# Scores and positions as pairs of 64-row products, with gathered queries and new instruction orders

## The chip, the cores and the metric

The kernel runs on all eight cores of one Trainium2 chip. Each core computes eight of the 64 batch elements and no core talks to another. The metric is the device time of the slowest core in microseconds.

## What is computed

Two attention layers follow each other on a batch of 64, with 128 queries and 77 context keys. Only what the change touches is shown; everything is in float32.

```
# layer 0: 16 query heads of 64, 4 key/value heads, rope, then a gated MLP
scores = einsum('bhqd,bhkd->bhqk', q, k) / sqrt(64)
probs  = softmax(scores + mask);  attn = einsum('bhqk,bhkd->bhqd', probs, v)
x1     = residual + attn @ Wo;    x1 = x1 + mlp(rmsnorm(x1))
# layer 1: 16 heads of 64, relative positions and segments, then LayerNorm, MLP, LayerNorm
ac = einsum('bqnd,bcnd->bnqc', q + content_bias, k)
bd = rel_shift(einsum('bqnd,brnd->bnqr', q + position_bias, r))
ef = where(segment, segment term 1, segment term 0)
probs = softmax((ac + bd + ef) / sqrt(64));  attn = einsum('bnqc,bcnd->bqnd', probs, v)
```

## The kernel before

Every engine has one list of calls, written out by hand at the end of its block; an engine works its list off in that order, and semaphores tie the lists together. The batch element is called f (or b, or m). Layer 0 of element f+1 runs between the parts of element f. Layer 1 of the first element begins when layer 0 of the last one ends, so the program has a layer-0 part, a part in which positions are computed for four elements at once, and a layer-1 part.

A pair of heads fills the 128 partitions: channel d of the even head stands on rows 0 to 63, that of the odd head on rows 64 to 127. Three products have 64 channels as their contraction:

- `scores0(f, k)` (L373), layer 0: four products for each of two halves k. The stationary operand is QT0, 128 rows by 128 queries. The moving operand is KT0, 154 columns: 77 with the upper head's rows set to zero, 77 with the lower's. Zeros make one 128-row product give both heads.
- `scores1(f, k)` (L463), layer 1: the same with KT1. Its stationary operand is read from QT1, which holds four elements interleaved (`QT1[f // GB][:, 4 * k + i, :, f % GB]`, GB = 4), so neighbouring queries of one element lie 16 bytes apart.
- `positions(n, banks)` (L443): the stationary operand is a block of QT1 with its four elements together (128 neighbouring values), the moving one is 2 x 108 columns of RB, again with zeros in one half. n runs from 0 to 15: 0 to 7 for the first four elements, 8 to 15 for the others.

The zero halves are written when the operands leave PSUM, with two instructions where one would do for a copy, each scaled by a column of ones and zeros (`head_of`): `evict_k` (L1042), `evict_keys` (L1091) and ScalarE's `relative_positions` (L1104), and VectorE's `relative_positions` (L1642).

One product of the kernel already has 64 rows: `position_biases` (L329), four products in each of four calls, lower half of the rows and upper half in turn into two PSUM banks. Two products have 64 output columns: `weigh_values0` (L387) and `weigh_values1` (L479).

Behind scores come VectorE's addition out of PSUM (`mask` L1509, `add_scores` L1671), `row_max` (L1515), ScalarE's `exps` (L1071), VectorE's `sums` (L1520, L1522) and `weigh` (L1527), TensorE's `transpose_probs` (L380), ScalarE's `evict_probs` (L1027), then the products with the values. The layer-1 queries are written into QT1 by VectorE's `evict_q1` (L1652). Positions leave PSUM in halves, one by ScalarE (L1127) and one by VectorE (L1659), into the two buffers `ev`; SyncE stores each pair of calls to DRAM with four transfers (`store_positions`, L234), and loads them back skewed for each element (`load_positions`, L242). GpSimd adds the mask table to them (`masked_positions`, L2136), VectorE adds the segment term (`add_positions`, L1665), and `add_scores` waits for that.

Of the kernel before, what the change touches and what calls it, by code (L numbers as in the profile page):

```python
# [12 lines left out]
ALU = mybir.AluOpType  # L13
# [13 lines left out]
JW = J + 2  # L27
# [80 lines left out]
def build(nc, d, out):  # L108
    with ExitStack() as ctx:
# [28 lines left out]
        head_of = sb("head_of", [128, 2])  # L138
        KT1 = sb("KT1", [128, CC, KB, 2, C])
# [17 lines left out]
        QT0, KT0 = sb("QT0", [128, CC, S]), sb("KT0", [128, 2, 2, C])  # L157
# [12 lines left out]
        se0_of = sb("se0_of", [128, 2, CC])  # L170
        dseB = sb("dseB", [128, CC, 2])
        RB, PB = sb("RB", [128, CC, 2, J]), part(QT1b, CC * H + NH * D, [CC, JW])
# [5 lines left out]
        X1, VA1 = [QT0[:, p, :] for p in range(2)], [x[0:C, :].rearrange("c (n d) -> c n d", d=D) for x in (QE, QB)]  # L178
        DS, MX1, RS1 = sb("DS", [128, NH]), sb("MX1", [128, NH]), sb("RS1", [128, NH])
# [17 lines left out]
        g = sems("pr", "head_ready small_ready zeroed r_ready rb_out pb_out pb_cols dseb_ready w_ready w_out dw_ready dw_out wc_out w_stored w_skewed "  # L197
                       "wm_ready qw_scaled vw_high vw_split key_ready key_out seg_ready nm_ready")
        e = sems("l1", "q_ready q_out bd_ready bd_out_act bd_out_dve dd_ready ds_ready t_seg bd_masked t_ready v_ready v_out "
# [103 lines left out]
        def _(pe):  # L303
# [79 lines left out]
            def weigh_values0(m, k):  # L383
                pe.wait_ge(a["kv_out"], m + 1)
                pe.wait_ge(a["pt_out"], 4 * m + 2 + 2 * k)
                for u in range(2):
                    mm = nc.tensor.matmul(ps[half(u), k, :], VA0[m % 2][:, 2 * k + u, :], PT[:, 8 * k + u:8 * k + 8:2, :],  # L387
# [49 lines left out]
            def positions(n, banks):  # L437
# [4 lines left out]
                for i in range(4):  # L442
                    mm = nc.tensor.matmul(ps[:, banks[i // 2], (i % 2) * 2 * CW:(i % 2 + 1) * 2 * CW],  # L443
                                          QT1[group][:, 4 * k + i, GS * tile:GS * (tile + 1), :].rearrange("p s b -> p (s b)"),
                                          RB[:, 4 * k + i, :, window(tile)], start=True, stop=True)
# [13 lines left out]
            def scores1(f, k):  # L459
                pe.wait_ge(e["q_out"], 2 * f + k + 1)  # L460
# [1835 lines left out]
```

## Time and profile before

| | |
|---|---|
| median of 3 runs | 330.59 us (330.29 to 347.06) |
| the profiled execution's own time | 329.97 us |
| span of its slowest core (core 4) | 328.2 us |
| spans of the eight cores | 323.3 to 328.2 us |
| TensorE, VectorE, ScalarE, GpSimd busy on core 4 | 291.2, 230.8, 212.3, 117.7 us |

The span runs from the first to the last instruction of the slowest core; the execution's own time has 1.77 us more around it. In the trace a float32 product appears as two passes, each with its weight load (PEld) and its matmul (PE), so a group of eight is four products. The time of a matmul in the trace is a latency: starts of consecutive ones lie closer together than one lasts.

### The profile page before, as it was taken

Reading aid. Unit: us, or ns where it says so; the run is one execution under the profiler, and the core shown is the slowest. Engines: PE = TensorE matmul, PEld = TensorE weight load, DVE = VectorE, ACT = ScalarE, POOL = GpSimd, SP = SyncE. Lnnn points to the kernel's source line nnn. Section 1 sums busy time; section 2 is a strip of 40 time slices with the busy share of each in tenths; the row PEclk is TensorE's granted clock in tenths of the full one; section 3 lists DMA queues with packets and bytes.
Section 4 is the critical chain, followed back from the end, with each engine's and each line's share of the span. In section 5 each row is a group of like instructions: output and inputs, shape, how many; then the busy total and the mean of one; then the engine's idle time right before and its main releaser. Section 6 shows DMA issues by size and latency. Waiting matters only on the chain.

```text
span 328.2 us, 5770 instructions; the slowest of 8 cores (323.3 to 328.2 us)
## 1 busy us (share of the span) xinstructions
PE 291.2 (89%) x2048; PEld 251.2 (77%) x2048; DVE 230.8 (70%) x440; ACT 212.3 (65%) x594; POOL 117.7 (36%) x115
## 2 busy tenths in 40 slices
PE   0578998799989898989999999999989999998973
PEld 0367495676969685878988998989978888977872
DVE  1667739478878889676775788484668597676854
ACT  3469679697857776576463166636867678675851
POOL 0546305534341703663006350510347045244121
PEclk9959589799999999999999999999999999999999
DMA  6997100100003700000556303044440303000000
GB/s 143 276 307 202 27 0 0 32 3 24 14 0 106 224 16 8 2 1 10 217 218 212 108 0 108 1 162 165 143 178 0 108 8 118 0 10 0 10 8 25
DMA packets 14932, 26.20 MB, mean 80 GB/s; under 512 B 5507, under 2 KB 10680, under 8 KB 14776
## 3 DMA queue, kind: packets, MB, share of 16 engines
q1 hardware_dynamic: 14904, 25.84, 24.4%
q8 instruction: 16, 0.26, 0.3%
q14 instruction: 12, 0.10, 0.1%
HBM read 16.54 MB, written 9.29 MB: 79 GB/s over the span
## 4 chain that ended last, share of the span: by engine, by line
PE 59%; DVE 18%; ACT 13%; issue 6%; DMA 2%; POOL 1%; SPq 1%; POOLq 0%; DVEq 0%; ACTq 0%
PE ps L463 8%; ACT P L1071 7%; PE ps L443 6%; PE ps L380 5%; PE ps L395 5%; PE ps L387 4%; PE ps L479 4%; PE ps L373 4%; PE ps L433 4%; DVE MX L1515 3%; DVE RS L1520 2%; PE ps L318 2%; PE ps L365 2%; DVE P L1527 2%; PE ps L423 2%
## 5 line engine op out<-in xcount | busy, mean ns | idle before, releaser
L1071 ACT ACTIVATE P<-P,MX 128x77 f32<-128x77 f32 x256 | 68.7, 351 | 9.4 <-DVE MX L1515 9.3
L1027 ACT COPY PT<-ps 77x512 f32<-77x512 f32 x64 | 35.3, 585 | 22.1 <-PE ps L380 21.9
L380 PE MATMUL ps<-ident,P 128*77 128x128 f32 x256 | 36.6, 279 | 5.9 <-DVE P L1527 5.8
L380 PEld LDWEIGHTS ps<-ident,P 128*77 128x77 f32 x256 | 29.8, 150 | 12.3 <-DVE P L1527 10.3
L1520 DVE TENSOR_REDUCE RS<-P 128x8 f32<-128x616 f32 x32 | 25.3, 790 | 17.4 <-ACT P L1071 17.1
L395 PEld LDWEIGHTS ps<-wo,AT 128*128 128x128 f32 x256 | 31.6, 192 | 3.9 <-ACT HNT L1060 1.6
L395 PE MATMUL ps<-wo,AT 128*128 128x128 f32 x256 | 33.7, 277 | 0.8 <-ACT HNT L1060 0.8
L2130 POOL TENSOR_TENSOR T<-segf,DS 128x1232 f32<-128x1232 f32 x8 | 18.6, 2330 | 41.9 <-DVE DS L1678 26.3
L2076 POOL TENSOR_TENSOR T<-QE,rope_q 128x1024 f32<-128x1024 f32 x7 | 18.0, 2565 | 40.7 <-ACT QE L1078 40.7
L1527 DVE TENSOR_TENSOR P<-P,RS 128x616 f32<-128x616 f32 x32 | 27.9, 871 | 0.8
L1515 DVE TENSOR_REDUCE MX<-P 128x8 f32<-128x616 f32 x32 | 25.4, 794 | 0.9
L1031 ACT COPY AT<-ps 128x512 f32<-128x512 f32 x32 | 18.6, 587 | 9.9 <-PE ps L479 5.1
L2140 POOL TENSOR_TENSOR rs<-ve,halfneg 128x1 f32<-128x1 f32 x16 | 10.0, 622 | 37.3 <-DVE ve L1703 34.2
L1509 DVE TENSOR_TENSOR P<-ps,MK 128x616 f32<-128x616 f32 x16 | 12.7, 797 | 14.1 <-PE ps L373 13.7
L2136 POOL TENSOR_TENSOR BD<-BD,WM 128x1232 f32<-128x1232 f32 x8 | 20.7, 2589 | 1.4 <-DMA BD<-bd_scratch 1.2
L373 PE MATMUL ps<-KT,QT 128*128 128x154 f32 x128 | 20.5, 306 | 0.6 <-ACT KT L1042 0.6
L387 PE MATMUL ps<-PT,VA 77*64 77x512 f32 x64 | 18.7, 673 | 1.7 <-ACT PT L1027 1.6
L1671 DVE TENSOR_TENSOR P<-ps,T 128x616 f32<-128x616 f32 x16 | 12.7, 797 | 10.2 <-PE ps L463 10.1
L373 PEld LDWEIGHTS ps<-KT,QT 128*128 128x128 f32 x128 | 18.4, 197 | 1.9 <-ACT KT L1042 1.4
L1048 ACT COPY QT<-ps 128x512 f32<-128x512 f32 x16 | 9.4, 588 | 13.7 <-PE ps L365 13.7
L1127 ACT COPY ev<-ps 128x432 f32<-128x432 f32 x16 | 8.2, 518 | 14.4 <-PE ps L443 14.3
L365 PEld LDWEIGHTS ps<-ident,T 128*128 128x128 f32 x64 | 8.7, 165 | 10.8 <-issue 6.9
(156 smaller groups left out, 699.6 us busy)
## 6 DMA issues: line engine op xcount, KB each, us to landing
bd_scratch<-ev SPq DMA_DIRECT2D x32, 216.0 KB, 2.5
BD<-bd_scratch SPq DMA_DIRECT2D x8, 848.5 KB, 4.5
w_scratch<-BD SPq DMA_DIRECT2D x1, 1648.0 KB, 5.9
wo<-in_wo_dram SPq DMA_DIRECT2D x2, 512.0 KB, 7.7
WM<-w_scratch SPq DMA_DIRECT2D x1, 616.0 KB, 5.0
P<-in_wq_dram SPq DMA_DIRECT2D x2, 256.0 KB, 4.6
XT<-in_xT_dram SPq DMA_DIRECT2D x8, 64.0 KB
XC<-in_x_dram SPq DMA_DIRECT2D x8, 64.0 KB
```

Source lines behind the costliest of these rows:

```text
L373: mm = nc.tensor.matmul(ps[:, S_BANKS[2 * k + i // 2], (i % 2) * 2 * C:(i % 2 + 1) * 2 * C], QT0[:, 4 * k + i, :], KT0[:, k, :, :].rearran ...
L380: mm = nc.tensor.transpose(ps[0:C, S_BANKS[n], (slot % 4) * S:(slot % 4 + 1) * S], P[:, slot, :], ident[:, :])
L387: mm = nc.tensor.matmul(ps[half(u), k, :], VA0[m % 2][:, 2 * k + u, :], PT[:, 8 * k + u:8 * k + 8:2, :], start=True, stop=True)
L395: mm = nc.tensor.matmul(ps[:, 5 if s is a else 4, 0:H], AT[:, c, :], (wo0 if s is a else t["wo1"])[:, c, :], start=(c == 0), stop=(c == CC ...
L443: mm = nc.tensor.matmul(ps[:, banks[i // 2], (i % 2) * 2 * CW:(i % 2 + 1) * 2 * CW], QT1[group][:, 4 * k + i, GS * tile:GS * (tile + 1), : ...
L463: mm = nc.tensor.matmul(ps[:, S_BANKS[2 * k + i // 2], (i % 2) * 2 * C:(i % 2 + 1) * 2 * C], QT1[f // GB][:, 4 * k + i, :, f % GB], KT1[:, ...
L1027: nc.scalar.copy(PT[:, 4 * n:4 * n + 4, :], ps[0:C, S_BANKS[n], :].rearrange("c (n q) -> c n q", n=4)).then_inc(s["pt_out"], 1)
L1071: last = nc.scalar.activation(P[:, n, :], P[:, n, :], ACT.Exp, bias=MX[:, n:n + 1])
L1515: nc.vector.tensor_reduce(MX[:, 8 * k:8 * k + 8], P[:, 8 * k:8 * k + 8, :], AX.X, ALU.max, negate=True).then_inc(s["s_max"], 1)
L1520: nc.vector.tensor_reduce(RS[:, h], P[:, h, :], AX.X, ALU.add).then_inc(s["sum_ready"], 1)
L1527: nc.vector.tensor_tensor(P[:, h, :], P[:, h, :], bcast_last(RS[:, h], C), ALU.mult).then_inc(s["p_normed"], 1)
L2136: nc.gpsimd.tensor_tensor(BD[f % 2][:, :, 0:C], BD[f % 2][:, :, 0:C], WM[:, :, :], ALU.add).then_inc(e["bd_masked"], 1)
```

## The change

The zero halves go. KT0, KT1 and RB hold both heads once, one under the other, and each product of 128 rows by 154 (or 216) columns becomes two products of 64 rows by 77 (or 108) columns, the lower rows into one PSUM bank and the upper rows into the next. The evictions that wrote zeros become single copies. Layer-1 scores take their queries from a new buffer QC, two of them, which ScalarE fills from QT1 with 16 new copies `gather_queries(f, k)`. Heads come out in another order (lower heads of a half together), so DW, WT and the reads of PT follow that order. `head_of` and its setup go. All five lists of calls except SyncE's are in a new order; the waits that are written between TensorE's calls change with them.

```diff
-        KT1 = sb("KT1", [128, CC, KB, 2, C])
+        KT1 = sb("KT1", [128, CC, KB, C])
-        QT0, KT0 = sb("QT0", [128, CC, S]), sb("KT0", [128, 2, 2, C])
+        QT0, KT0 = sb("QT0", [128, CC, S]), sb("KT0", [128, 2, C])
-        RB, PB = sb("RB", [128, CC, 2, J]), part(QT1b, CC * H + NH * D, [CC, JW])
+        RB, PB = sb("RB", [128, CC, J]), part(QT1b, CC * H + NH * D, [CC, JW])
+        QC = two("QC", [128, CC, S])
...
             def scores0(f, k):
                 for i in range(4):
-                    mm = nc.tensor.matmul(ps[:, S_BANKS[2 * k + i // 2], (i % 2) * 2 * C:(i % 2 + 1) * 2 * C], QT0[:, 4 * k + i, :],
-                                          KT0[:, k, :, :].rearrange("p u c -> p (u c)"), start=True, stop=True)
+                    for u in range(2):
+                        mm = nc.tensor.matmul(ps[:, S_BANKS[2 * k + u], i * C:(i + 1) * C], QT0[half(u), 4 * k + i, :],
+                                              KT0[half(u), k, :], start=True, stop=True)
...
             def positions(n, banks):
-                                          RB[:, 4 * k + i, :, window(tile)], start=True, stop=True)
+                    for u in range(2):
+                        mm = nc.tensor.matmul(ps[:, banks[u], i * CW:(i + 1) * CW],
+                                              QT1[group][half(u), 4 * k + i, GS * tile:GS * (tile + 1), :].rearrange("p s b -> p (s b)"),
+                                              RB[half(u), 4 * k + i, window(tile)], start=True, stop=True)
...
             def scores1(f, k):
-                pe.wait_ge(e["q_out"], 2 * f + k + 1)
+                pe.wait_ge(e["qc_out"], 2 * f + k + 1)
-                                          QT1[f // GB][:, 4 * k + i, :, f % GB],
-                                          KT1[:, 4 * k + i, f % KB, :, :].rearrange("p u c -> p (u c)"), start=True, stop=True)
+                    for u in range(2):
+                        mm = nc.tensor.matmul(ps[:, S_BANKS[2 * k + u], i * C:(i + 1) * C], QC[f % 2][half(u), 4 * k + i, :],
+                                              KT1[half(u), 4 * k + i, f % KB, :], start=True, stop=True)
...
             def evict_k(f):
-                for u in range(2):
-                    last = nc.scalar.activation(KT0[:, :, u, :], ps[:, 2, 0:2 * C].rearrange("p (k c) -> p k c", k=2), ACT.Copy,
-                                                scale=head_of[:, u:u + 1])
-                last.then_inc(a["kt_out"], 1)
+                nc.scalar.copy(KT0[:, :, :], ps[:, 2, 0:2 * C].rearrange("p (k c) -> p k c", k=2)).then_inc(a["kt_out"], 1)
...
             def evict_keys(pair, j, bank):
+                nc.scalar.copy(KT1[:, 2 * j:2 * j + 2, slots, :],
+                               ps[:, bank, 0:4 * C].rearrange("p (k b c) -> p k b c", k=2, b=2)).then_inc(g["key_out"], 1)
...
+            def gather_queries(f, k):
+
+                act.wait_ge(e["q_out"], 2 * f + k + 1)
+                nc.scalar.copy(QC[f % 2][:, 4 * k:4 * k + 4, :], QT1[f // GB][:, 4 * k:4 * k + 4, :, f % GB]).then_inc(e["qc_out"], 1)
```

In the lists, three moves are spoken of below. TensorE's `project_relative` calls and `project_kv(1)` stand earlier at the start, and VectorE's `relative_positions(0)` stands ahead of `rope(0)`. VectorE's `negative_mask` moves from element 2 to the positions of the first four elements, behind `evict_positions(2, 5)`. `scores0(7, 1)` stands behind `positions(4)` where it stood behind `positions(3)`.

## Rows read from the trace of the kernel before

**Rows 1.** The page: span, busy time by engine, granted clock in 40 slices.
```profile
span 328.2 us, 5770 instructions; the slowest of 8 cores (323.3 to 328.2 us)
...
PE 291.2 (89%) x2048; PEld 251.2 (77%) x2048; DVE 230.8 (70%) x440; ACT 212.3 (65%) x594; POOL 117.7 (36%) x115
...
PEclk9959589799999999999999999999999999999999
```

**Rows 2.** Windows of core 4: busy of PE, PEld, DVE, ACT, POOL; clock, DMA.
```profile
20.00:151.50 131.50, 120.30 (x792) 96.27 (x791) 99.39 (x167) 100.09 (x279) 53.15 (x57) 0.94 0.18 53
151.50:166.00 14.50, 14.22 (x83) 13.63 (x81) 9.44 (x16) 8.36 (x24) 3.10 (x2) 1.00 0.40 164
166.00:187.00 21.00, 20.88 (x174) 18.88 (x175) 13.73 (x26) 7.47 (x20) 6.82 (x5) 1.00 0.50 181
187.00:315.00 128.00, 123.07 (x935) 111.69 (x935) 91.92 (x187) 85.92 (x251) 44.02 (x33) 1.00 0.18 65
```

**Rows 3.** Chain that ended last, shares by line: first 151.5 to 166, then 187 to 315.
```profile
by line: PE ps L443 60.5%; PE ps L373 14.4%; ACT P L1071 6.6%; DVE P L1527 5.6%; DVE RS L1520 5.6%; ACT ev L1127 3.6%; PE ps L365 2.3%; DVE RS L1522 1.5%; issue 1.0%
...
by line: PE ps L463 21.0%; PE ps L479 10.8%; PE ps L380 8.1%; PE ps L443 7.3%; ACT P L1071 6.5%; PE ps L395 5.8%; issue 4.0%; PE ps L498 3.7%; DVE MX L1515 3.1%; DVE P L1527 2.8%; DVE RS L1520 2.4%; PE ps L492 2.2%; PE ps L85 2.2%; DVE P L1
```

**Rows 4.** TensorE's groups by shape: matmuls (PE), then weight loads (PEld).
```profile
L373 PE MATMUL ps<-KT,QT 128*128 128x154 f32 x128 | 20.5, 306 | 0.6 <-ACT KT L1042 0.6
L463 PE MATMUL ps<-KT,QT1a 128*128 128x154 f32 x64 | 16.4, 399 | 0.0
L443 PE MATMUL ps<-RB,QT1a 128*128 128x216 f32 x64 | 12.4, 348 | 0.0
...
L463 PEld LDWEIGHTS ps<-KT,QT1a 128*128 128x128 f32 x64 | 15.6, 327 | 0.2 <-ACT AT L1031 0.2
L338 PEld LDWEIGHTS ps<-dseB,QT1b 128*128 128x128 f32 x16 | 1.9, 192 | 0.0
```

**Rows 5.** Timeline, TensorE: one call or stretch of each of the three products.
```profile
154.51 1.21 PE L373 MATMUL ps<-KT,QT 128*128 128x154 f32 x8
...
159.53 6.19 PE L443 MATMUL ps<-RB,QT1a 128*128 128x216 f32 x32
...
187.11 2.03 PE L463 MATMUL ps<-KT,QT1a 128*128 128x154 f32 x8
```

**Rows 6.** Timeline around one call of position_biases: start, duration, engine, line.
```profile
50.05 0.28 PE L395 MATMUL ps<-wo,AT 128*128 128x128 f32 x1
50.25 0.19 PEld L329 LDWEIGHTS ps<-QT1b,ones 64*128 64x128 f32 x2
...
50.36 0.37 PEld L329 LDWEIGHTS ps<-QT1b,ones 64*128 64x128 f32 x4
...
50.88 0.34 PE L329 MATMUL ps<-QT1b,ones 64*128 64x206 f32 x2
51.15 0.14 PEld L380 LDWEIGHTS ps<-ident,P 128*77 128x77 f32 x1 [0.25 <-issue]
```

**Rows 7.** Groups of ScalarE and VectorE: busy us, mean ns of one, idle before.
```profile
L1091 ACT ACTIVATE KT<-ps,head_of 128x308 f32<-128x308 f32 x32 | 14.7, 522 | 0.8 <-PE ps L318 0.7
L1048 ACT COPY QT<-ps 128x512 f32<-128x512 f32 x16 | 9.4, 588 | 13.7 <-PE ps L365 13.7
L1042 ACT ACTIVATE KT<-ps,head_of 128x154 f32<-128x154 f32 x16 | 5.4, 390 | 3.4 <-PE ps L359 3.4
L1104 ACT ACTIVATE RB<-ps,se_of,head_of 128x204 f32<-128x204 f32 x8 | 3.6, 550 | 0.0
...
L1652 DVE TENSOR_TENSOR QT1a<-ps,cbs 128x512 f32<-128x512 f32 x8 | 8.6, 1094 | 4.6 <-PE ps L433 4.6
L1555 DVE TENSOR_TENSOR HT<-TH,ps 128x512 f32<-128x512 f32 x8 | 5.5, 683 | 0.1
```

**Rows 8.** Timeline: stores of the first four elements' positions, and their first use.
```profile
155.79 13.75 SPq L234 DMA_DIRECT2D bd_scratch<-ev  x16
...
181.32 1.43 DVE L1665 TENSOR_TENSOR T<-T,BD 128x1232 f32<-128x1232 f32 x1
```

More of the change, by code:

```diff
@@ L386, in weigh_values0 @@
                 for u in range(2):
-                    mm = nc.tensor.matmul(ps[half(u), k, :], VA0[m % 2][:, 2 * k + u, :], PT[:, 8 * k + u:8 * k + 8:2, :],
+                    mm = nc.tensor.matmul(ps[half(u), k, :], VA0[m % 2][:, 2 * k + u, :], PT[:, 8 * k + 4 * u:8 * k + 4 * u + 4, :],
                                           start=True, stop=True)
@@ L816, in _ @@
             positions(10, (4, 3))
-            pe.wait_ge(e["pt_out"], 6)
-            scores1(2, 0)
+            pe.wait_ge(e["bd_out_act"], 10)
+            values(2, 0)
+            transpose_probs(1, 1, e)
             pe.wait_ge(e["bd_out_dve"], 11)
@@ L821, in _ @@
             positions(11, (4, 3))
-            values(2, 0)
+            pe.wait_ge(e["pt_out"], 6)
+            scores1(2, 0)
             transpose_probs(1, 2, e)
@@ L962, in _ @@
             segments_out(7)
+            project_out(5, 0, e)
             transpose_probs(6, 1, e)
+            pe.wait_ge(e["v_out"], 14)
+            values(7, 0)
+            up1(4)
+            project_out(5, 1, e)
+            pe.wait_ge(e["pt_out"], 26)
+            scores1(7, 0)
             transpose_probs(6, 2, e)
             transpose_probs(6, 3, e)
-            pe.wait_ge(e["ds_ready"], 8)
-            down1(4)
             pe.wait_ge(e["pt_out"], 27)
@@ L1102, in relative_positions @@
                     c = 2 * c2 + k
-                    for u in range(2):
-                        last = nc.scalar.activation(RB[:, c, u, :], ps[:, 3 + c2 % 3, k * J:(k + 1) * J], ACT.Identity,
-                                                    scale=head_of[:, u:u + 1], bias=se0_of[:, u, c:c + 1])
+                    last = nc.scalar.activation(RB[:, c, :], ps[:, 3 + c2 % 3, k * J:(k + 1) * J], ACT.Identity, bias=se0[:, c:c + 1])
                 last.then_inc(g["rb_out"], 1)
@@ L1262, in _ @@
             evict_qt(4, 1)
+            evict_x1(1)
             normed(2)
+            exps(4, 0, a)
+            evict_q(5, 0)
             evict_normed(2)
-            exps(4, 0, a)
+            evict_q(5, 1)
             exps(4, 1, a)
-            evict_q(5, 0)
-            evict_q(5, 1)
             exps(4, 2, a)
@@ L1495, in constants @@
                 nc.vector.memset(ones[:, :], 1.0).then_inc(a["consts"], 1)
-                nc.vector.memset(head_of[:, :], 0.0).then_inc(g["head_ready"], 1)
-                dve.wait_ge(g["head_ready"], 1)
-                for u in range(2):
-                    last = nc.vector.memset(head_of[half(u), u:u + 1], 1.0)
-                last.then_inc(g["head_ready"], 1)
             def mask(f, k):
@@ L1640, in relative_positions @@
                     c = 2 * c2 + k
-                    for u in range(2):
-                        last = nc.vector.tensor_scalar(RB[:, c, u, :], ps[:, 3 + c2 % 3, k * J:(k + 1) * J],
-                                                       se0[:, c:c + 1], head_of[:, u:u + 1], ALU.add, ALU.mult)
+                    last = nc.vector.tensor_scalar(RB[:, c, :], ps[:, 3 + c2 % 3, k * J:(k + 1) * J], se0[:, c:c + 1], None, ALU.add)
                 last.then_inc(g["rb_out"], 1)
@@ L1822, in _ @@
             weigh(5, 0, a)
-            mean_squares(7)
+            rope_sin(6)
             sums(5, 1, a)
+            weigh(5, 1, a)
+            residual0(4)
             gate_times(3)
-            weigh(5, 1, a)
-            rope_sin(6)
-            residual0(4)
+            up_times(3)
             rope(6)
-            up_times(3)
             mean_mlp(4)
-            evict_q1(2, 0, 4)
             mask(6, 0)
             row_max(6, 0, a)
+            evict_q1(2, 0, 4)
+            sums(6, 0, a)
             evict_q1(2, 1, 5)
@@ L2006, in _ @@
-            evict_rows(6)
+            centre(1, 2)
+            dve.wait_ge(e["zb_ready"], 4)
+            normed(0, 4)
+            dve.wait_ge(e["nrm2"], 3)
+            mlp_residual(3)
+            evict_rows(6)
+            statistics(1, 3)
+            sums(6, 0, e)
+            weigh(6, 0, e)
             add_scores(6, 1)
             row_max(6, 1, e)
-            sums(6, 0, e)
-            weigh(6, 0, e)
-            centre(1, 3)
+            evict_segments(7)
+            normed(1, 2)
```

858 lines of the change are left out of this document (417 added, 441 removed).

## The prediction

> **What bounds the kernel now.** I read the page first: TensorE is busy 89% of the span, VectorE 70%, ScalarE 65%, and the granted clock is at its full level from slice 9 on, lower only in the first 65 us [rows 1]. The windows by stage come next, because an average hides stages. Layer 0 (20 to 151.5 us) has TensorE busy 120.3 of 131.5, the positions of the first four elements 14.2 of 14.5, layer 1 (187 to 315 us) 123.1 of 128, while VectorE and ScalarE there have 91.9 and 85.9 [rows 2]. Busy counts the tails of matmuls, so the third view is the chain of waits. It runs through TensorE: in the positions' stretch L443 and L373 hold 60.5% and 14.4%; in layer 1 the named TensorE lines add up to 61.1%, L463 (layer-1 scores) alone 21.0%, which is 26.9 us [rows 3]. So a TensorE microsecond saved in layer 1 is worth something like 0.6 us, and one added in layer 0 costs less, as TensorE has more room there.
>
> **Pace of the three products.** Durations of matmuls are latencies; the pace is (first start to last end, less one duration) over one less than the count. From the timeline [rows 5] and the mean durations [rows 4]: layer-0 scores (1.21 - 0.31)/7 = 0.129 us a pass, positions (6.19 - 0.35)/31 = 0.188 (small waits included), layer-1 scores (2.03 - 0.40)/7 = 0.233. The last two products differ from each other in an odd direction: 154 columns take longer than 216. The weight load says why: 327 ns for L463 against 192 for L338 [rows 4]; L463 reads its queries at a step of 16 bytes. A weight load of 128 neighbouring columns alone sets a pace of (1.9 - 0.19)/15 = 0.114 us (L338, whose matmuls have two columns) [rows 4].
>
> **What a pair of 64-row products costs.** The kernel has one such product, L329 [rows 6]. Its two weight loads start together (two within 0.19 us, where one lasts 0.19) and the next two start 0.11 us later; so the halves' loads and matmuls run side by side, and a pair of passes is set by the slower of its 128-column load (0.114) and its moving columns. Columns are at most 108 of L443's 216, so half of 0.188, 0.094; 77 columns are half of 0.129, 0.064. I take 0.114 a pair, 8 x 0.114 = 0.91 us a call. Ends: 8 x 0.064 = 0.51 if loads never bound, 16 x 0.114 = 1.82 if loads took turns. The row is nearest to 0.91.
>
> Saved per call, 16 calls of each: layer-1 scores 1.86 - 0.91 = 0.95, in all 15.2 us; positions 1.50 - 0.91 = 0.59, 9.4 us; layer-0 scores 1.03 - 0.91 = 0.12, 1.9 us.
>
> **What changing shape costs.** Ahead of L329 the last L395 matmul starts at 50.05, and L329's first load at 50.25: loads are not pulled ahead across the change. At the normal pace the next matmul would have begun at 50.16, so 0.09 us is lost, and the first matmul waits 0.11 for its own weights: 0.20. Leaving is alike: last matmul 50.88, next load 51.15, 0.27 where the pair's pace was 0.18 [rows 6]. I counted the changes between 128-row, 64-row and 64-column products in both lists: 56 before, 124 after. By stretch: layer 0 from 30 to 56, first positions 0 to 2, the rest up to 187 us 4 to 6, layer 1 22 to 60. Each new one costs from 0 (TensorE waits for a semaphore there anyway) to 0.27; I take 0.20.
>
> TensorE's sum by stretch: layer 0, -14 x 0.12 + 26 x 0.20 = **+3.5**; first positions, -8 x 0.59 - 2 x 0.12 + 2 x 0.20 = **-4.5**; up to 187 us **+0.4**; layer 1, -16 x 0.95 - 8 x 0.59 + 38 x 0.20 = **-12.3**. In all -12.9 us.
>
> The Trainium skill, "TensorEngine Tiling (Array Packing)", section Theoretical Speedup, promises up to 2x where the contraction is at most 64. By that a call would take about 0.51 us, and 48 calls would give back 19 us more. The trace disagrees: for these column counts the weight load's 0.114 us is the floor.
>
> **ScalarE and VectorE.** Gone: one of two instructions of 0.52 us in 16 key evictions (8 in layer 0, 8 in layer 1), of 0.39 us in 8 `evict_k`, and 4 of 8 of 0.55 us in `relative_positions`, some 13.6 us of ScalarE in all, 9.5 of it in layer 0 [rows 7]; VectorE loses 4 instructions at the start. Added: 16 gathers of 128x512. The trace shows no ScalarE read of SBUF at a 16-byte step. Below, a copy of that size out of PSUM takes 0.59 us (L1048). Beside it, VectorE writing QT1 at that step takes 1.09 where the same size without a step takes 0.68, 0.41 more [rows 7]; above, weights at that step go at 0.233 against 0.114, twice, so 1.2. I take 1.0 (0.59 + 0.41): 16 us, 13 of the gathers behind 187 us. There ScalarE goes from 85.9 to 85.9 + 13 - 4.2 = 94.7 in about 120 us. Its idle quarter hides them; behind a gather in ScalarE's queue stand exps and evictions, for which VectorE and TensorE wait. If nothing hides them, they cost 13 us. The wait of `scores1` on `qc_out` costs nothing, as each gather stands a whole stage of the softmax ahead of its scores.
>
> The Trainium skill, "SBUF — State Buffer", section Specifications (TRN2), says that SBUF lines hold 16 bytes and each access to a new line pays. L463's loads agree (327 against 192 ns), and the rule speaks for the dear end of the gather, 1.2 us; the sum would be 3 us of ScalarE worse.
>
> **Other moves.** No SyncE call moves. Its stores follow the evictions: 13.75 us for four tiles, 3.4 us each, where a tile of positions now takes about 4; so faster positions soon wait for the two `ev` buffers [rows 8]. `negative_mask` now comes at about 157 us, and GpSimd's two mask-table passes (2.6 us each, as the positions' pass) end some 163 us, well ahead of the first use of positions at 181 us [rows 8]: nothing. `relative_positions(0)` ahead of `rope(0)` delays the first queries by about 1 us, while TensorE fills its wait there with `project_relative`: nothing net.
>
> **What reaches the end.** Layer 0: of +3.5 about half, as TensorE is waiting there 11 of 131.5 us [rows 2], +1.7; of 9.5 us less ScalarE work a quarter, -2.5; together -0.8. First positions: half of -4.5, limited by VectorE's evictions and the stores, -2.2. Up to 187 us: +0.4. Layer 1: TensorE's share of the chain, 0.61 x -12.3 = -7.5; late next are `sums` behind exps, and `weigh`. Sum: -10.1. From the profiled execution's 329.97 us (span 328.2 and 1.77 around it) that gives 319.9; the median of the runs is 0.62 above that execution, so I predict **320 us**, own range 315 to 325.
>
> **Rivals.**
> - *The softmax takes over* (0.17). In layer 1, 39% of the chain is not TensorE's named lines [rows 3]; with TensorE quicker, max, exps, sums and weigh (in series per half) set the pace. Then 30% of -12.3 arrives, -3.7, the first positions give -1, layer 0 pays +1.7 with nothing back: -3, 327 us. Against it: VectorE and ScalarE are busy only 72% and 67% there [rows 2].
> - *All of it arrives* (0.10): -12.9 and -2.5, 315 us.
> - *Pairs cost half* (0.04): 19 us more on TensorE, 0.61 of it on the path, 308 us. Against it: L338's pace [rows 4].
> - *ScalarE's gathers end up on the path, slower than before* (0.07). Place: ScalarE's queue in layer 1, where gathers stand among exps and evictions of probabilities. Price: 13 x 1.2 = 15.6 us; 330 - 10.1 + 15.6 = 335.5, with stalls behind them up to 340. It decides from 10.1/13 = 0.78 us per gather, if all are exposed. For it: the 16-byte step; against it: a quarter of ScalarE is idle.
> - *The pairs don't run side by side* (0.04): L329's two halves use the same matrix of ones, these don't. At 1.82 a call, 48 calls cost 44 us more, 0.61 on the path: 347 us. Against it: loads that start together [rows 6].
>
> **The numbers.** The forecast has 0.58. A measurement of this kernel tells about 2% from no change. Faster by over 2% (under 324 us): most of the forecast, 0.51, and both faster rivals, 0.14: 0.65. Slower by over 2%: 0.04 and most of the gather rival, 0.05: 0.09. Within 2%: 0.26. The range 311 to 330 leaves out the ends of the rivals on both sides.
>
> **What would show it.** L463 with weight loads near 190 ns and two starts within 0.01 us; a scores call near 0.9 us plus about 0.2 at either end; gathers near 1.0 us; TensorE's share of the chain in layer 1 lower and that of L463 halved; the distance from first layer-1 scores to the end of the span some 7 us shorter. Wrong if loads of the halves take turns, if gathers are among the releasers of `sums` or `transpose_probs`, or if layer 0 is longer by over 3 us.

## The result, and the profile after

The changed kernel's profiled execution takes 312.68 us, with a span of 310.9 on its slowest core; before it was 329.97 and 328.2. The ratio to the kernel before is 0.952, 95% interval 0.939 to 0.966, which is about 15.8 us off 330.4. Of the four runs (312.68, 316.35, 327.75, 327.85 us) the last two were disturbed and are left out of it, so the interval, of two runs, is wide.

The page of the changed kernel, beside [rows 1]:

```profile
span 310.9 us, 6505 instructions; the slowest of 8 cores (307.3 to 310.9 us)
...
PE 273.2 (88%) x2432; PEld 227.3 (73%) x2432; DVE 229.0 (74%) x431; ACT 215.6 (69%) x582; POOL 115.9 (37%) x115
...
PEclk9975999979999999999999999999999999999999
```

Its windows on core 3, cut at the same events as [rows 2] (busy of PE, PEld, DVE, ACT, POOL; clock, DMA):

```profile
20.00:146.20 126.20, 118.11 (x892) 93.33 (x890) 99.82 (x156) 91.12 (x256) 47.39 (x56) 0.95 0.20 56
146.20:160.00 13.80, 12.06 (x180) 11.32 (x179) 10.57 (x20) 10.08 (x29) 5.30 (x3) 1.00 0.45 178
...
178.80:298.00 119.20, 110.03 (x1137) 95.00 (x1137) 90.20 (x189) 95.76 (x256) 45.04 (x33) 1.00 0.20 73
```

TensorE is busy 18 us less, while its share of the span has hardly moved (89% to 88%): the end came forward with it. In layer 1 ScalarE has gone from 85.9 us of busy time to 95.8 (94.7 was worked out beforehand), and the granted clock is still at its full level there.

Groups of the changed kernel that answer to [rows 4, 7]:

```profile
L373 PE MATMUL ps<-KT,QT 64*128 64x77 f32 x256 | 19.5, 296 | 1.6 <-ACT QT L1033 1.1 <-ACT KT L1029 0.4
L465 PEld LDWEIGHTS ps<-KT,QC 64*128 64x128 f32 x256 | 15.5, 187 | 3.5 <-ACT PT L1016 1.3 <-issue 0.7 <-DVE QT1b L1642 0.5
L1121 ACT COPY QC<-QT1a 128x512 f32<-128x512 f32 x8 | 9.0, 1136 | 0.0
L1121 ACT COPY QC<-QT1b 128x512 f32<-128x512 f32 x8 | 8.9, 1134 | 0.0
...
L1075 ACT COPY KT<-ps 128x308 f32<-128x308 f32 x16 | 6.7, 422 | 0.8 <-PE ps L317 0.8
L1029 ACT COPY KT<-ps 128x154 f32<-128x154 f32 x8 | 2.3, 290 | 3.9 <-PE ps L358 3.9
```

Weights of layer-1 scores load in 187 ns where they took 327. A gather costs 1.13 us, the sixteen together 18. The key evictions are half as many; one costs 0.42 us where it was 0.52 (layer-1 keys), and 0.29 where it was 0.39 (layer-0 keys).

The timeline of TensorE, one stretch of positions with a call of scores, and one call of layer-1 scores:

```profile
146.20 2.04 PE L444 MATMUL ps<-RB,QT1a 64*128 64x108 f32 x32
148.07 1.03 PE L373 MATMUL ps<-KT,QT 64*128 64x77 f32 x16
148.94 1.09 PE L444 MATMUL ps<-RB,QT1a 64*128 64x108 f32 x16
...
253.32 0.60 PE L380 MATMUL ps<-ident,P 128*77 128x128 f32 x4
253.85 1.12 PE L465 MATMUL ps<-KT,QC 64*128 64x77 f32 x16
254.91 0.66 PE L380 MATMUL ps<-ident,P 128*77 128x128 f32 x4
```

A pair of passes costs (2.04 - 0.28)/15 = 0.117 us in positions (0.28 is the mean duration of L444), and between positions, with no change of shape, scores cost (148.94 - 148.07)/8 = 0.109. Among 128-row products a call of layer-1 scores holds TensorE for 254.91 - 253.85 = 1.06 us, the change of shape at its end included.

**Where the time went.** One core's span is a poor measure of 15 us here: the slowest core of before was already 4.4 us behind the others at its third element, where its clock was low [rows 1]. So I read, from the traces of all eight cores, when certain calls of TensorE start, and take the median core. The table holds before, after and all twelve experiments; the columns are the first layer-0 scores of the third element, the first and the eighth call of positions, the first layer-1 scores, the time from these to the last call of layer-1 scores ("layer 1"), TensorE's busy time and its waits in that time, the end of the span (all us), the clock granted from 180 to 300 us (mean of the cores), and the ratio to before with its interval. Each column is a median by itself, so busy and waits can add up to 0.4 us more or less than layer 1.

```
kernel              3rd el. pos 1  pos 8  sc1 first  layer 1   busy  waits    end   clock  ratio
before               59.6   147.3  159.9   182.9     116.6    112.2   4.3   324.0   1.00
after                55.3   145.1  155.5   177.7     107.4     99.5   7.9   309.7   1.00   0.952 (0.939 to 0.966)
ops_old_order        57.6   145.8  155.7   179.0     118.4    105.0  13.8   321.4   0.95   0.996 (0.992 to 0.999)
old_order_gpsimd     58.1   146.0  155.9   179.0     112.9    103.4   9.5   315.8   0.96   0.989 (0.984 to 0.994)
order_old_ops        58.8   149.3  162.4   184.7     119.0    113.5   5.5   329.0   1.00   1.010 (1.007 to 1.013)
halves_first         54.3   144.2  154.6   176.8     126.7    109.3  17.0   328.1   0.91   none
pairs_no_gather      54.2   143.9  154.3   176.5     119.2    113.8   5.1   321.2   1.00   0.991 (0.986 to 0.996)
scores1_unpaired     53.8   143.6  154.1   176.3     108.3    100.0   8.3   309.1   1.00   0.959 (0.952 to 0.966)
layer0_unpaired      54.7   145.4  156.4   178.7     107.7     99.6   8.0   310.9   1.00   0.954 (0.949 to 0.959)
both_unpaired        55.0   145.8  156.8   179.0     108.3    100.0   8.3   311.8   1.00   0.961 (0.957 to 0.965)
positions_unpaired   59.5   149.3  162.7   184.9     110.8    103.2   7.6   320.2   1.00   0.985 (0.980 to 0.989)
rb_twice             58.1   147.6  158.1   180.2     107.7     99.6   8.1   312.5   1.00   0.961 (0.956 to 0.965)
gathers_twice        54.5   145.5  155.9   178.1     124.6    109.8  15.1   327.3   0.90   1.016 (1.009 to 1.023)
gathers_on_gpsimd    54.7   144.4  154.8   177.7     107.5     99.6   7.9   309.8   1.00   0.968 (0.963 to 0.974)
```

Before against after: -2.2 us by the first positions, -2.2 within their eight calls, -0.8 between these and layer 1, -9.2 in layer 1, together -14.3 at the end. In layer 1 TensorE's busy time fell by 12.7 us and its waits grew by 3.6.

The ratio goes by the slowest of eight cores, and the clock of the first 60 us differs from core to core within one execution. In the change it was granted at 0.75 to 1.00 from 20 to 40 us, and cores reach the first positions between 142.7 us (clock 1.00) and 146.2 us (0.76). These 3.5 us are 1% of the time, so two ratios that lie 1% apart can do so by this alone.

### The profile page after: what moved, and what is told of

Read it like the earlier page. It is cut to its first block and busy times, and to the rows that moved or that the text cites. A ratio compares the mean times of both kernels' runs of the same rounds, so it can differ in the third digit from the quotient of the medians.

```text
span 310.9 us, 6505 instructions; the slowest of 8 cores (307.3 to 310.9 us)
## 1 busy us (share of the span) xinstructions
PE 273.2 (88%) x2432; PEld 227.3 (73%) x2432; DVE 229.0 (74%) x431; ACT 215.6 (69%) x582; POOL 115.9 (37%) x115
## 5 line engine op out<-in xcount | busy, mean ns | idle before, releaser
L380 PE MATMUL ps<-ident,P 128*77 128x128 f32 x256 | 37.0, 281 | 6.3 <-DVE P L1523 6.3
L380 PEld LDWEIGHTS ps<-ident,P 128*77 128x77 f32 x256 | 29.6, 150 | 11.6 <-DVE P L1523 6.3
L395 PE MATMUL ps<-wo,AT 128*128 128x128 f32 x256 | 33.8, 279 | 0.0
L395 PEld LDWEIGHTS ps<-wo,AT 128*128 128x128 f32 x256 | 31.0, 192 | 3.0 <-issue 2.0
L1523 DVE TENSOR_TENSOR P<-P,RS 128x616 f32<-128x616 f32 x32 | 30.1, 939 | 0.8
L2128 POOL TENSOR_TENSOR BD<-BD,WM 128x1232 f32<-128x1232 f32 x8 | 21.8, 2722 | 5.0 <-DMA BD<-bd_scratch 5.0
L373 PE MATMUL ps<-KT,QT 64*128 64x77 f32 x256 | 19.5, 296 | 1.6 <-ACT QT L1033 1.1
L373 PEld LDWEIGHTS ps<-KT,QT 64*128 64x128 f32 x256 | 17.3, 204 | 4.8 <-issue 3.7
L465 PE MATMUL ps<-KT,QC 64*128 64x77 f32 x256 | 17.8, 279 | 1.2 <-ACT PT L1016 0.9
L387 PE MATMUL ps<-PT,VA 77*64 77x512 f32 x64 | 16.9, 613 | 1.4 <-ACT PT L1016 1.4
L465 PEld LDWEIGHTS ps<-KT,QC 64*128 64x128 f32 x256 | 15.5, 187 | 3.5 <-ACT PT L1016 1.3
L433 PE MATMUL ps<-x1T,wq 128*128 128x128 f32 x128 | 17.3, 280 | 0.7 <-ACT HNT L1045 0.4
L433 PEld LDWEIGHTS ps<-x1T,wq 128*128 128x128 f32 x128 | 15.7, 192 | 2.9 <-DVE HT L1551 1.6
```

The source lines that it names most:

```text
L373: mm = nc.tensor.matmul(ps[:, S_BANKS[2 * k + u], i * C:(i + 1) * C], QT0[half(u), 4 * k + i, :], KT0[half(u), k, :], start=True, stop=True)
L380: mm = nc.tensor.transpose(ps[0:C, S_BANKS[n], (slot % 4) * S:(slot % 4 + 1) * S], P[:, slot, :], ident[:, :])
L395: mm = nc.tensor.matmul(ps[:, 5 if s is a else 4, 0:H], AT[:, c, :], (wo0 if s is a else t["wo1"])[:, c, :], start=(c == 0), stop=(c == CC ...
L433: mm = nc.tensor.matmul(ps[:, bank, i * S:(i + 1) * S], t["wq1"][:, c * 128:(c + 1) * 128], x1T[:, b, :], start=True, stop=True)
L465: mm = nc.tensor.matmul(ps[:, S_BANKS[2 * k + u], i * C:(i + 1) * C], QC[f % 2][half(u), 4 * k + i, :], KT1[half(u), 4 * k + i, f % KB, :] ...
L1523: nc.vector.tensor_tensor(P[:, h, :], P[:, h, :], bcast_last(RS[:, h], C), ALU.mult).then_inc(s["p_normed"], 1)
```

## The experiments

**The products without the orders: ops_old_order.** All that the change does to the products and evictions, but the lists of calls are those of before. The 16 gathers stand in ScalarE's list at places of my choosing, ahead of each element's scores:

```diff
             evict_probs(4, 3, e)
+            gather_queries(5, 1)
```

> The changed operations in the lists of the kernel before; only the 16 gathers are put into ScalarE's list. If the operations carry the gain (TensorE's layer-1 scores above all), the fast time is 316 to 321 us, the distance from the first layer-1 scores to the last is shorter than before by 10 us or more, and the third element's layer-0 scores start some 3 to 8 us earlier than before's. If the new lists carry it, the time is 325 us or more, and the start of the third element's scores hardly moves.

Measured 327.39 us. Some of the early gain stays (the third element 2.0 us earlier than before, between the two theories; positions 9.9 us instead of 12.6), and layer 1 loses all of its gain: 118.4 us. VectorE's waits from 178 us on, of this kernel (line waited for, total us, times, longest):

```profile
DVE RS L1528 <- ACT P L1068: 14.2, 9, 4.3
...
DVE P L1673 <- PE ps L465: 6.2, 3, 3.3
```

of the changed kernel:

```profile
DVE RS L1516 <- ACT P L1056: 5.3, 5, 2.1
...
DVE P L1661 <- PE ps L465: 4.6, 5, 2.3
```

The top line is `sums` waiting for ScalarE's exps: 14.2 us against 5.3. That is VectorE's wait. TensorE itself, on the same core, waits little for the softmax's last step `weigh` and most for other work of ScalarE:

```profile
PE ps L458 <- ACT HNT L1137: 2.4, 1, 2.4
PE ps L493 <- ACT HNT L1137: 1.9, 1, 1.9
...
PE ps L380 <- DVE P L1535: 0.6, 2, 0.3
```

So ScalarE, with the gathers in its list, is late. A second thing follows. The windows of ops_old_order in layer 1:

```profile
200.00:220.00 20.00, 16.91 (x174) 14.11 (x174) 11.51 (x23) 11.67 (x30) 5.41 (x3) 0.83 0.23 91
...
260.00:280.00 20.00, 17.30 (x136) 14.86 (x137) 11.46 (x25) 15.07 (x40) 7.75 (x7) 0.83 0.16 52
280.00:300.00 20.00, 17.08 (x172) 14.92 (x170) 14.57 (x36) 13.05 (x34) 6.54 (x6) 0.91 0.02 4
```

In 20 us TensorE is busy only 17, and the granted clock is no longer 1.00; over the cores it is 0.946 from 180 to 300 us. In the table, TensorE's waits are 5.9 us longer than in the change and its busy time 5.5: about half of the 11.0 lost is waiting, and the other half goes with the clock.

**The orders without the products: order_old_ops.** The new lists with the products and evictions of before; the gathers are taken out, and VectorE's `constants` stands first, since the columns of `head_of` are needed earlier.

```diff
-            gather_queries(0, 0)
...
             clear_pads()
+            constants()
```

> The new lists with the operations of before (no gathers, 128-row products, evictions that write zeros; the constants are set first in VectorE's list, as the zeros need them). If the lists carry the early gain (5 to 8 us up to the third element's scores), that gain shows here too and the time is 321 to 326 us, with layer 1 as long as before. If the operations carry it, the time is 329 us or more.

1.010: the orders alone cost 1%, as expected if the products carry the gain (329 us or more; 331.82 measured). About half of it (2.4 of 5.0 us on the median core) is in layer 1; 2.0 are there by the first positions, where `constants` has moved too. Neither part of the change, put together in this way, brings much alone; together they bring 4.8%.

**One piece of the order: halves_first.** In VectorE's list of the changed kernel, the second half's addition and maximum are put ahead of the first half's `sums` in four elements.

```diff
+            add_scores(1, 1)
+            row_max(1, 1, e)
             sums(1, 0, e)
             weigh(1, 0, e)
-            add_scores(1, 1)
...
-            row_max(1, 1, e)
```

> The change as it is, but in VectorE's list, for elements 1, 2, 5 and 6 of layer 1, the addition and row maximum of the second half stand ahead of the sums and weigh of the first, as they already do for 0, 3, 4 and 7. Theory: where each element's halves stand matters by where VectorE's list is ahead of TensorE's, so doing it everywhere makes weigh of the first half, and with it the transposes, 2 to 3 us later in four elements: layer 1 two to six us longer, ratio to before 0.955 to 0.975. Rival: adding both halves ahead of the sums is better in itself, since ScalarE's exps of both are then under way: layer 1 shorter by up to 2 us.

Worse by far more than expected: two executions took 331.36 (the profiled one) and 331.42 us, and layer 1 126.7 us, 19.3 more than the change. No ratio is on record. The trace shows both halves of the price. TensorE and VectorE from 195 us on, halves_first:

```profile
196.66 0.80 DVE L1661 TENSOR_TENSOR P<-ps,T 128x616 f32<-128x616 f32 x1 [0.93 <-PE ps L465]
197.50 0.79 DVE L1511 TENSOR_REDUCE MX<-P 128x8 f32<-128x616 f32 x1
198.21 0.78 DVE L1516 TENSOR_REDUCE RS<-P 128x8 f32<-128x616 f32 x1
...
199.26 1.20 DVE L1523 TENSOR_TENSOR P<-P,RS 128x616 f32<-128x616 f32 x1
...
197.40 1.16 PE L395 MATMUL ps<-wo,AT 128*128 128x128 f32 x8
200.52 0.66 PE L380 MATMUL ps<-ident,P 128*77 128x128 f32 x4 [1.97 <-DVE P L1523]
201.11 1.15 PE L444 MATMUL ps<-RB,QT1b 64*128 64x108 f32 x16
202.87 2.05 PE L444 MATMUL ps<-RB,QT1b 64*128 64x108 f32 x16 [0.62 <-ACT ev L1115]
```

VectorE waits for scores that TensorE has only just computed, adds and takes their maximum, and only then weighs the first half. So the transposes of that half (L380) wait 1.97 us. And then another call of the same 16 matmuls, L444, takes 2.05 us where the one ahead of it took 1.15: the clock has fallen to its lower level, 1.2 GHz. In the changed kernel the same two calls, at the same place in the list:

```profile
197.71 0.80 DVE L1516 TENSOR_REDUCE RS<-P 128x8 f32<-128x616 f32 x1
...
198.77 0.80 DVE L1523 TENSOR_TENSOR P<-P,RS 128x616 f32<-128x616 f32 x1
...
199.25 1.16 PE L395 MATMUL ps<-wo,AT 128*128 128x128 f32 x8
200.24 0.60 PE L380 MATMUL ps<-ident,P 128*77 128x128 f32 x4
```

`weigh` ends at 199.57, while TensorE is busy with L395, and L380 waits for nothing. The windows of halves_first show the falls of the clock behind the idle stretches:

```profile
200.00:205.00 5.00, 3.86 (x37) 3.34 (x38) 1.58 (x7) 3.02 (x9) 0.59 (x1) 0.76 0.13 51
205.00:210.00 5.00, 5.00 (x39) 4.16 (x39) 3.09 (x6) 2.59 (x7) 0.00 (x0) 0.56 0.31 127
...
220.00:225.00 5.00, 1.43 (x21) 1.27 (x18) 3.88 (x7) 0.61 (x2) 0.00 (x0) 0.81 0.00 0
225.00:230.00 5.00, 5.00 (x25) 5.00 (x25) 0.86 (x3) 4.08 (x14) 2.26 (x1) 0.51 0.45 178
```

From 225 to 230 TensorE is busy all the time, at half the clock, and gets 25 matmuls done. Over the cores the clock is 0.905 from 180 to 300 us. TensorE's list is that of the change, and its busy time in layer 1 is 9.8 us longer (109.3 against 99.5), its waits 9.1 (17.0 against 7.9): half of the 19.3 us is the clock. My theory counted only the waits.

**Are the gathers to blame in the old order? old_order_gpsimd.** As ops_old_order, with the gathers in GpSimd's list.

```diff
-            gather_queries(1, 0)
...
             mask_table_again()
+            gather(1, 0)
+            gather(1, 1)
```

> The new products in the lists of before, as in the run of that kind, but with the gathers in GpSimd's list and none in ScalarE's. Theory A: in that run layer 1 stayed at 118 us because gathers that I had put in ScalarE's list stood in the way of exps and evictions; with GpSimd doing them (1.2 to 1.6 us each, GpSimd is idle over half the time there) layer 1 falls to 108 to 112 us and the ratio to 0.96 to 0.97. Theory B: the old lists themselves hold it (the softmax's turn on VectorE against the order of TensorE's calls); layer 1 stays at 115 us or more, ratio 0.985 to 1.0.

Between the two theories: layer 1 112.9 us, half of the way back, ratio 0.989. TensorE's waits fall from 13.8 us to 9.5, so 4.3 us of waiting in ops_old_order came from gathers in ScalarE's queue at places that I had chosen badly. Against the change 5.5 us are left, 1.6 of waits and 3.9 of busy time. The cores of this one execution tell the two apart. Layer 1 on core 7, then on core 0 (busy of PE, PEld, DVE, ACT, POOL; clock, DMA):

```profile
177.70:286.70 109.00, 99.40 (x1026) 84.96 (x1025) 84.68 (x164) 72.71 (x214) 60.05 (x42) 1.00 0.21 76
...
177.10:297.90 120.80, 111.29 (x1026) 94.86 (x1025) 86.93 (x164) 73.04 (x214) 59.15 (x42) 0.89 0.19 68
```

Waits are alike (9.6 and 9.5 us); with the clock at 1.00 TensorE's busy time is that of the change, and layer 1 is 1.6 us longer than there. So the old order costs little as long as the clock stays up, and on seven of the eight cores it didn't. Why it stayed up on core 7 is not shown.

**Are the gathers needed? pairs_no_gather.** The pairs read QT1 at its 16-byte step, and ScalarE's 16 gathers are left out.

```diff
-                pe.wait_ge(e["qc_out"], 2 * f + k + 1)
+                pe.wait_ge(e["q_out"], 2 * f + k + 1)
...
-  ... QC[f % 2][half(u), 4 * k + i, :],
+  ... QT1[f // GB][half(u), 4 * k + i, :, f % GB],
```

> The changed kernel without gathers: pairs read their queries from QT1 at the step of 16 bytes. If the contiguous queries are what the pairs live on, a call of layer-1 scores takes 1.9 us again and layer 1 is longer than in the changed kernel by 5 to 10 us: 319 to 324 us. If the 18 us of gathers on ScalarE cost as much as they save, the time is the changed kernel's, 312 to 315 us, or less.

Layer 1 takes 119.2 us, at a clock of 1.00: a loss by pace alone. The group of weight loads in this kernel, then one call of layer-1 scores in its timeline:

```profile
L465 PEld LDWEIGHTS ps<-KT,QT1a 64*128 64x128 f32 x128 | 15.6, 324 | 1.2 <-issue 0.5 <-DVE QT1b L1626 0.5
```

```profile
178.97 2.09 PE L465 MATMUL ps<-KT,QT1a 64*128 64x77 f32 x16
```

A pair of passes costs (2.09 - 0.40)/7 = 0.24 us (0.40 is the mean duration): not pairs set this call's time but the step of its queries. The gathers buy 11.8 us of layer 1, more than the 5 to 10 expected.

**What do pairs of scores bring? scores1_unpaired, layer0_unpaired, both_unpaired.** One 128-row product again, zeros in the keys, in layer 1 (queries from QC), in layer 0, and in both; positions stay pairs. The keys concerned are again evicted twice, so these runs undo pairs and single evictions together.

```diff
-                    for u in range(2):
-                        mm = nc.tensor.matmul(..., QC[f % 2][half(u), 4 * k + i, :],
-                                              KT1[half(u), 4 * k + i, f % KB, :], start=True, stop=True)
+                    mm = nc.tensor.matmul(..., QC[f % 2][:, 4 * k + i, :],
+                                          KT1[:, 4 * k + i, f % KB, :, :].rearrange("p u c -> p (u c)"), start=True, stop=True)
```

> The changed kernel with layer-1 scores as 128-row products of 154 columns again, from the gathered queries, with zeros in the keys; positions stay pairs, and are evicted into the old order of heads. If pairs of scores give back at the changes of shape what they save (1.03 us a call against 0.91 and two changes of 0.2), the time is within 3 us of the changed kernel's. If pairing carries the gain of layer 1, it is longer by 5 us or more.

> The changed kernel with layer-0 scores as 128-row products of 154 columns again (keys with zeros, two evictions of 0.39 us each). If the prediction's sum for layer 0 holds, pairs cost TensorE there more at the changes of shape (26 x 0.2 us) than they save (14 x 0.12), so layer 0 is as long as in the changed kernel or up to 2 us shorter, and the time is within 3 us of it. If the shorter layer 0 of the changed kernel comes from its pairs and single evictions, layer 0 is 2 us or more longer.

> Scores of both layers as four 128-row products of 154 columns with zeros in the keys again, from the gathered queries in layer 1; positions stay pairs, lists as in the change. The two single runs of this kind were within 1 us of the changed kernel, each with fewer changes of shape (26 and 32 by my count) and more ScalarE work for keys. Theory: pairs of scores give nothing at 77 columns, so this is within 0.6% of the changed kernel, either side. Rival: pairs of scores help a little where TensorE is full (layer 1) and the two losses add, 1% or more slower; other rival: changes of shape cost more than the pairs save and this is the fastest, 1% faster.

Layer 1 is 0.9 us longer without its pairs (0.5 of it TensorE's busy time, 15 calls), 0.3 without those of layer 0; both without, 2.1 us at the end, and the three intervals overlap that of the change. Pairs of scores bring at most that. The ratio of both_unpaired, 0.9% above the change's, lies between its theory (within 0.6%) and its rival (1% or more). In scores1_unpaired a 128-row call between transposes takes 257.18 - 256.13 = 1.05 us, against 1.06 for the pairs, and four transposes ahead of it take 0.43 us where they take 0.53 ahead of the pairs.

The Trainium skill, "TensorEngine Tiling (Array Packing)", section Theoretical Speedup, promises up to 2x where the contraction is 64. For these 77 columns the two calls just given show no speedup, 1.06 us against 1.05.

**What do pairs of positions bring? positions_unpaired and rb_twice.** The first goes back to 216 columns, with zeros in RB and so two evictions each. The second keeps the pairs and only evicts RB twice.

```diff
-                                              RB[half(u), 4 * k + i, window(tile)], start=True, stop=True)
+                                          RB[:, 4 * k + i, :, window(tile)], start=True, stop=True)
```

```diff
+                    for u in range(2):
-                    last = nc.scalar.activation(RB[:, c, :], ps[...], ACT.Identity, bias=se0[:, c:c + 1])
+                        last = nc.scalar.activation(RB[:, c, u, :], ps[...], ACT.Identity, bias=se0[:, c:c + 1])
```

> The changed kernel with positions as 128-row products of 216 columns again (RB with zeros, evicted into the new order of heads). If TensorE sets the pace of the first positions, their stretch (first to eighth call) is 2 to 3 us longer than in the changed kernel, layer 1 some 1 to 3 us longer, the time 3 to 6 us longer. If evictions and stores set it, the stretch is as long as in the changed kernel and the time within 2 us of it.

> The change as it is, but each of the 8 evictions of the relative positions into RB (VectorE and ScalarE, 0.4 to 0.5 us each) is done twice, the second into a place that nothing reads; the pairs of positions stay. Theory: in the run without pairs of positions it was these evictions at the start, not the products, that put the third element's layer-0 scores and everything behind them 4 us later and lowered the granted clock in the first 40 us. Then this run begins its first positions 3 to 4 us later than the changed kernel (145 us), keeps the first positions' 10.4 us and a layer 1 of 107 to 108 us, and is 1 to 1.3% slower than the changed kernel. Rival: the delay belongs to something else of that run (the scaled constants ahead of it, or the larger operand); then this run is within 0.3% of the changed kernel.

Without pairs the eight calls take 13.4 us instead of 10.4, and layer 1 (with the other eight) 110.8 instead of 107.4: 3.0 and 3.4 us. But that kernel is also 4.2 us late at the first positions, so it ends 10.5 us later where 3 to 6 were expected. rb_twice is late there by 2.5 with the pairs kept, where 3 to 4 were expected. The doubled evictions are small (rb_twice, VectorE and ScalarE, twice as many as in the change):

```profile
L1635 DVE TENSOR_SCALAR RB<-ps,small 128x204 f32<-128x204 f32 x8 | 2.9, 424 | 0.0
L1086 ACT ACTIVATE RB<-ps,small 128x204 f32<-128x204 f32 x8 | 2.7, 422 | 0.0
```

Four more on either engine, 1.7 us each, side by side. The clock from 20 to 40 us is 0.91 on the median core of the change, 0.71 in rb_twice and 0.66 in positions_unpaired. It also differs from core to core of one run (0.75 to 1.00 in the change), and so cores can be compared at the same clock. At 1.00 from 20 to 40 us, the first positions start at 142.9 and 142.7 us in the change (cores 4 and 5) and at 143.6 and 144.1 in rb_twice (cores 1 and 4). So about 1.0 of the 2.5 us is there at full clock, and the rest goes with the clock; whether the evictions lower it is not shown.

**Is ScalarE's idle quarter large enough? gathers_twice, gathers_on_gpsimd.** Each gather done twice, the second into a buffer that nothing reads, with the scores released behind the second; and the gathers in GpSimd's list, none in ScalarE's.

```diff
+                for to in (QC, QD):
-                nc.scalar.copy(QC[f % 2][:, 4 * k:4 * k + 4, :], ...).then_inc(e["qc_out"], 1)
+                    last = nc.scalar.copy(to[f % 2][:, 4 * k:4 * k + 4, :], ...)
+                last.then_inc(e["qc_out"], 1)
```

```diff
+            gather(1, 0)
+            gather(1, 1)
...
-            gather_queries(1, 0)
```

> Each gather is followed by a second one into a buffer that nobody reads, so ScalarE has 16 x 1.13 = 18 us more, 13 of the gathers in layer 1. If ScalarE's idle time hides gathers, the time is within 3 us of the changed kernel's. If they stand on the path, as the rival of the prediction has it, it is 8 to 15 us longer.

> The gathers move from ScalarE to GpSimd's list, two behind each pass over the segments, with a wait on the scores that read the buffer last. If ScalarE's 18 us are on the path in layer 1, layer 1 is 3 to 8 us shorter than in the changed kernel. If they are hidden, or if GpSimd's gathers (I expect 1.5 to 2.5 us each) hold up its small steps of the LayerNorms, the time is the changed kernel's or longer.

Taking the gathers off ScalarE changes nothing in layer 1 (107.5 us). Its ratio of 0.968 lies a little above the change's, with intervals that overlap; in its trace the median core ends where the change's does (309.8 us), but core 0 had a clock of 0.50 from 20 to 40 us, reached the first positions at 151.5 us and ended at 318.4. Doubling them costs 17.2 us in layer 1 for 13 x 1.13 = 14.7 us of copies, more than if all were exposed, and more than the 8 to 15 us expected. Waits and windows of gathers_twice:

```profile
DVE P L1664 <- PE ps L466: 13.0, 6, 5.7
DVE ev L1652 <- PE ps L445: 8.4, 5, 4.6
DVE RS L1519 <- ACT P L1057: 7.7, 6, 2.1
```

```profile
200.00:220.00 20.00, 16.63 (x171) 14.46 (x171) 11.63 (x20) 13.72 (x30) 5.70 (x4) 0.83 0.21 84
...
260.00:280.00 20.00, 18.35 (x144) 16.42 (x143) 13.21 (x33) 13.44 (x38) 5.97 (x4) 0.74 0.16 51
```

and the shares by line of its chain from 178 to 316 us:

```profile
by line: PE ps L396 10.3%; PE ps L466 10.0%; PE ps L481 8.7%; PE ps L381 8.2%; ACT QD L1123 7.2%; ACT QC L1123 7.2%; PE ps L445 6.5%; ACT P L1057 4.4%; PE ps L494 4.0%; ACT PT L1017 3.8%; PE ps L434 3.5%; PE ps L85 2.8%; PE ps L318 2.3%; PE
```

By their sum the second copies would have fitted: in layer 1 of the change ScalarE is idle 119.2 - 95.8 = 23.4 us. Yet both copies stand in the chain, with 14.4% of it. What is queued behind a gather comes late: TensorE's longest waits on this core are for ScalarE's evictions (ev 3.4 us, PT 2.9, QE 2.5), and VectorE waits 13.0 us for scores. TensorE's waits are 7.2 us longer than in the change, and its busy time, with the clock at 0.904 over the cores, 10.3.

## Why the prediction came out as it did

The forecast was 320 us, 10.1 off; about 15.8 came by the ratio, 14.3 on the median core. The sign and the main mechanism held (layer-1 scores get quicker when their queries lie side by side, and most of that reaches the end); what was put down for layer 0, for changes of shape and for the lists did not. By steps:

- **A pair of passes at 0.114 us**: right, 0.109 and 0.117. L465's weights at 187 ns came as said.
- **A change of shape at 0.20 us**: half right. Leaving costs 1.06 - 8 x 0.109 = 0.19 us; entering costs 0.10, by the transposes ahead of a call (0.53 against 0.43). By these the +7.6 us in the sum for layer 1 was some 2 us too dear, an estimate.
- **First positions, "half of -4.5", -2.2**: -2.2 measured, and undoing the pairs gives back 3.0. The reason holds too: TensorE now waits 13.80 - 12.06 = 1.7 us in that stretch, where it waited 0.3 [rows 2].
- **"Up to 187 us, +0.4"**: -0.8, small.
- **Layer 0, "of +3.5 about half", +1.7, and -2.5 from ScalarE**: the first term was too dear. -2.2 us came by the first positions instead of -0.8, and at equal clock it is more: with 1.00 from 20 to 40 us they start at 146.7 us before (core 7) and at 142.9 and 142.7 in the change (cores 4 and 5), -3.9. At that clock layer0_unpaired starts them 0.9 later than the change (143.5 to 143.9, three cores) and rb_twice 1.0 later. So the pairs of layer 0, together with their single evictions, save 0.9 where +1.7 was put down for the pairs, and the evictions of RB at the start, which I had put down among ScalarE's in general, are a part of the -2.5. What brings the other 2 us stays open.
- **Layer 1, "0.61 x -12.3 = -7.5"**: -9.2 on the median core. TensorE's busy time there fell by 12.7, near the sum of -12.3, although the changes of shape in it were too dear; what balances them I have not worked out (the new lists also move other products into and out of that stretch, 8 matmuls more in all). Its waits grew by 3.6, so about 0.72 of the saving arrived, and the share of the chain, 0.61, was too low. The chain of the changed kernel can't be followed back through layer 1 (the lines that it names add up to some 30%), so the check that I had set, L463's share halved, can be made only in a sibling: 10.0% for scores in gathers_twice, 24.4% in pairs_no_gather.
- **Gathers at 1.0 us, "its idle quarter hides them"**: 1.13 us, and hidden, since moving them to GpSimd brings nothing. The reason given was not enough: gathers_twice would fit into the idle time too and does not hide. What hides the 16 is where they stand: at my places in the old order they cost 4.3 us of TensorE's waits and 1.6 of its busy time. A gather takes 1.13 us against 0.59 for the copy out of PSUM, and the dear end of 1.2 us was the nearer one; the two also differ in where they read, so the share of the step is not separated. The Trainium skill, "SBUF — State Buffer", section Specifications (TRN2), says that each access to a new 16-byte line pays. The 1.13 us agree with it.
- **The lists, valued at nothing**: this is the step that was wrong in kind. I went through three moves under "other moves" and took the rest as given. With the lists of before, the same products bring 0.4% with my places for the gathers and 1.1% with the gathers on GpSimd. What the new lists save against the latter in layer 1 is 1.6 us of waits, and 3.9 of busy time that goes with the clock. That ops_old_order takes 327.39 us, the place of the rival in which the softmax takes over (327), does not show that rival's mechanism: `sums` wait 14.2 us for exps, but TensorE's own waits there are mostly for ScalarE's other work, with 0.6 us for `weigh`, and half of the loss goes with the clock. With the gathers on GpSimd TensorE waits 3.6 us for `weigh` (core 7), 2.2 more than in the change; the softmax is a limit of about that size. Likewise gathers_twice ends at 335.22 us, the place of the gather rival (335.5), but 10.3 of its 17.2 us go with the clock, which that rival did not hold.
- **The clock in layer 1**: no step or rival held it, as before it stays at full level [rows 1, 2]. In the four variants in which TensorE waits longest there (9.5 to 17.0 us) its busy time is longer than in the change by 3.9 to 10.3 us, at a granted clock of 0.90 to 0.96; the changed kernel lost none.

The total lies near the rival "all of it arrives" (315), but not by its split, so that is chance: that one had layer 0 at +1.0, positions at -4.5 and layer 1 at -12.3.

## What to carry to other kernels

Shortening the products of the busiest engine is worth only what the order of the others' calls lets through: test new products and new orders apart and together, as here -0.4% (-1.1% with the gathers out of ScalarE's way), +1% and -4.8%. Look at the clock in each: the cores of one run can differ in it, and those at the same clock are the ones to compare. An operand read at a 16-byte step may cost more than the shape of the product, as here 11.8 us of layer 1 against 3.4 for pairs of positions and 0.9 for pairs of scores; look at the weight loads first. An engine's idle share does not say that work fits in: ask what stands behind the added instruction, and whether TensorE would wait for it.

## What the runs showed that I had not expected

- TensorE's clock fell in the middle of layer 1 in four kernels in which a reordered or added instruction of another engine left it waiting longer: in halves_first from 1.00 to 0.56 and 0.51 in stretches of 5 us, behind waits of 1.97 and 3.58 us, and half of what the edit cost (9.8 of 19.3 us) is this second price. It is not the list alone: in old_order_gpsimd, with waits of 9.6 and 9.5 us, core 7 kept 1.00 and needed 109.0 us, core 0 had 0.89 and needed 120.8.
- Pairs of 64-row products of 77 columns are hardly quicker than one 128-row product of 154 once changes of shape are paid: undoing them in layer 1 lengthens TensorE's busy time by 0.5 us in 15 calls. With 108 columns they are, by about 0.5 us a call: undoing them there lengthens it by 3.7 us in 8 calls.
- GpSimd does the same gather in 1.20 us (from QT1a) and 1.64 us (from QT1b), where ScalarE takes 1.13, and the traces show no loss from it in layer 1.
